# Preparing a small table of weights for a graph attention kernel: four one-row products become one turn and sixteen full-array turns, with other fillers and another order

### What does this kernel compute?

```python
def reference(x, adj, ...):                     # x: 32 x 256 nodes x 256
    h = relu(layernorm(x))
    x = x + L0(h, adj, ...)
    h = relu(layernorm(x))
    return x + L1(h, adj, ...)                  # one head, slope 0.2

def _gat_heads(x, adj, W, a):                   # W_heads: 4 x 256 x 256, a_heads: 4 x 512
    Wh = einsum('bnf,hfo->bhno', x, W)
    f1 = einsum('bhno,ho->bhn', Wh, a[:, :O])
    f2 = einsum('bhno,ho->bhn', Wh, a[:, O:])
    e = f1[:, :, :, None] + f2[:, :, None, :]
    e = where(adj > 0, where(e > 0, e, 0.01 * e), -1e9)
    return einsum('bhnm,bhmo->bhno', softmax(e), Wh)

# L0: heads, elu, a merging layer of the same kind (W_out, a_out), elu,
#     a feed-forward block (w1, b1, w2, b2), layernorm with gamma and beta
```

### Which lines change?

The load of a_heads lands as sixteen rows of 128 on sixteen partitions. TensorE turns these once (turn_a), VectorE copies the 128x16 result out of PSUM (keep_a, the first step of its list), and spread_a then consists of four turns for each head, sixteen in all, each of one column read 128 times over against the identity. The fillers are 7, 2 and 5 products in place of 5, 1 and 5, the second lot between turn_a and the spreads and no longer behind the first turn of x. The order of all engines and the places in PSUM are new, in all stages; some small steps go to another engine (o_hi 2 to ScalarE, a residual to GpSimd, an add_b2 to VectorE and others). VectorE's list has steps of the second graph's statistics between the last folds. The sizes of everything else stay.

```diff
 MERGE_ORDER = ('h1', 'h2', 'h0', 'h3')
-IDLE_PRODUCTS = (5, 1, 5)
+IDLE_PRODUCTS = (7, 2, 5)
...
 TENSOR = {
...
-    "spread_a 2": (1,),
-    "spread_a 1": (2,),
-    "spread_a 0": (3,),
-    "spread_a 3": (4,),
-    "turn_x m1": (5, None, None, None),
-    "keep_clock 1": (6,),
-    "whole 0 1": (7,),
+    "turn_a": (1,),
+    "keep_clock 1": (2,),
+    "spread_a 1": (3,),
+    "spread_a 0": (4,),
+    "spread_a 2": (5,),
+    "spread_a 3": (6,),
+    "turn_x m1": (7, None, None, None),
...
-    "whole 1 1": (9,),
-    "whole 0 0": (10,),
-    "fcol": (11, None, None, None),
-    "row h2": (12, 41, 53, 71),
...
-    "whole 1 0": (17,),
...
+    "whole 0 1": (9,),
+    "whole 1 1": (10,),
+    "whole 0 0": (11,),
+    "fcol": (12, None, None, None),
+    "row h2": (13, 44, 53, 68),
...
+    "whole 1 0": (18,),
...
-    "keep_clock 2": (136,),
...
+    "keep_clock 2": (137,),
...
 VECTOR = {
...
-    "norm_x m1": (6, None, None, None),
-    "fold_heads 0 0": (7,),
-    "norm_x m0": (8, None, None, None),
-    "fold_heads 1 0": (9,),
+    "keep_a": (0,),
...
+    "norm_x m1": (7, None, None, None),
+    "fold_heads 0 0": (8,),
+    "norm_x m0": (9, None, None, None),
...
-    "fold_heads 2 0": (11,),
-    "fold_heads 1 1": (12,),
+    "fold_heads 1 0": (11,),
+    "fold_heads 2 0": (12,),
...
-    "fold_heads 2 1": (14,),
-    "fold_heads 3 1": (15,),
-    "stats x": (None, 16, 20, 46),
-    "aggregate x": (None, 17, 29, 52),
-    "var_eps x": (None, 18, 32, 60),
-    "fcol": (19, None, None, None),
...
+    "stats x": (None, 14, 20, 38),
+    "fold_heads 2 1": (15,),
+    "aggregate x": (None, 16, 21, 56),
+    "fold_heads 1 1": (17,),
+    "var_eps x": (None, 18, 24, 61),
+    "fold_heads 3 1": (19,),
+    "fcol": (22, None, None, None),
...
 PLACE = {
...
-    "spread_a 2": (0,),
-    "spread_a 1": (1,),
-    "spread_a 0": (2,),
-    "spread_a 3": (4,),
-    "turn_x m1": (3, None, None, None),
-    "keep_clock 1": (5,),
...
+    "turn_a": (0,),
+    "keep_clock 1": (1,),
+    "spread_a 1": (0,),
+    "spread_a 0": (1,),
+    "spread_a 2": (2,),
+    "spread_a 3": (3,),
+    "turn_x m1": (4, None, None, None),
...
@@ -512,9 +515,8 @@
         Wl = sb("Wl", [P, K, LW])
 
         fold = sb("fold", [P, K * F + 2 * KH])
-
-        a_rows = sb("a_rows", [P, 2 * D])
-        ones = sb("ones", [P, P])
+        a_rows = sb("a_rows", [4 * H, P])
+        a_cols = sb("a_cols", [P, 4 * H])
 
 
         LATE = {"a_out": 2 * D, "a_last": 2 * O1, "gamma": D, "beta": D}
@@ -525,6 +527,7 @@
         def late_vector(name):
             return late[:, LATE_AT[name]:LATE_AT[name] + LATE[name]]
 
+        ones = sb("ones", [P, P])
         ident = sb("ident", [P, P])
         table_in = sb("table_in", [P, M])
         half_neg = sb("half_neg", [P, M])
@@ -633,6 +636,7 @@
         mask_made, head_folded = done("dve make_mask"), sem("head_folded")
         folded_at = {use: 2 * (i + 1) for i, use in enumerate(use for use in in_order(VECTOR) if use[0] in [f"fold_heads {h} {k}" for h in range(H) for k in range(K)])}
         set_up_dve = sem("set_up_dve")
+        a_turned, a_kept = done("pe turn_a"), done("dve keep_a")
         a_spread = done("pe spread_a")
         folds_split, out_folded, last_folded = sem("folds_split"), sem("out_folded"), sem("last_folded")
 
@@ -652,7 +656,7 @@
             kind, kept = {"rows": ("rows_keep", rows_kept), "turn_x": ("x_lo", hT_lo) if g > 0 else ("whole_x", whole_x_done),
                           "turn_x1": ("x1_keep", h1T_kept), "ffn_up": ("ffn_relu", up_relu), "ffn_down": ("gamma_y", y_gamma),
                           "whole": ("whole_keep", whole_kept), "fcol": ("fcol", fcol_first), "values": ("value_lo", val_lo),
-                          "merge": ("merge_keep", wo_kept), "last_values": ("last_keep", last_kept)}[what]
+                          "merge": ("merge_keep", wo_kept), "last_values": ("last_keep", last_kept), "turn_a": ("keep_a", a_kept)}[what]
             return kept.all(" ".join([kind] + of), g)
 
         def places(name, g):
@@ -1085,7 +1089,7 @@
                 act.wait_ge(*last_made.whole(f"last_values {m}", g))
                 hi_copy(last_vals[g % 2][:, m, :], bank(f"last_values {m}", g)[:, 0:LW], last_kept)
 
-            load(a_rows[0:P:P // H, :], a_heads, loaded_a)
+            load(a_rows[:], a_heads.rearrange("h (r p) -> (h r) p", p=P), loaded_a)
 
             act.wait_ge(constants_made, CONSTANTS)
 
@@ -1107,6 +1111,11 @@
 
             def low_part(src, hi, lo, finished):
                 nc.vector.tensor_tensor(lo, src, hi.bitcast(F32), ALU.subtract).then_inc(finished, 1)
+
+            def keep_a():
+
+                dve.wait_ge(*a_turned.whole("turn_a", 0))
+                nc.vector.tensor_copy(a_cols[:], bank("turn_a", 0)[:, 0:4 * H]).then_inc(a_kept.on["dve"], 1)
 
             def w_hi(i, k):
 
@@ -1466,13 +1475,24 @@
                     ins = nc.tensor.matmul(out_ap, l, r, start=first and i == 0, stop=final and i == 2)
                 return ins
 
+            def turn_a():
+
+                freed(pe, "turn_a", 0)
+                pe.wait_ge(constants_made, CONSTANTS)
+                pe.wait_ge(loaded_a, 16)
+                nc.tensor.transpose(bank("turn_a", 0)[:, 0:4 * H], a_rows[:], ident[0:4 * H, 0:4 * H]).then_inc(a_turned.on["pe"], 1)
+
+            def spread(cols, first, width, to, finished):
+
+                for j in range(width):
+                    last = nc.tensor.transpose(to[:, j * P:(j + 1) * P], cols[:, first + j:first + j + 1].to_broadcast([P, P]), ident[:])
+                last.then_inc(finished.on["pe"], 1)
+
             def spread_a(h):
 
-                quarter = slice(P // H * h, P // H * h + 1)
                 freed(pe, f"spread_a {h}", 0)
-                pe.wait_ge(loaded_a, 16)
-                nc.tensor.matmul(bank(f"spread_a {h}", 0), ones[quarter, :], a_rows[quarter, :], start=True, stop=True
-                                 ).then_inc(a_spread.on["pe"], 1)
+                pe.wait_ge(*a_kept.whole("keep_a", 0))
+                spread(a_cols, 4 * h, 4, bank(f"spread_a {h}", 0), a_spread)
 
             def row(g, n):
 
@@ -1557,8 +1577,6 @@
             def turn_x(g, m=None):
 
                 freed(pe, "turn_x" if m is None else f"turn_x m{m}", g)
-                if g == 0:
-                    pe.wait_ge(constants_made, CONSTANTS)
                 for at in halves_of(m):
                     pe.wait_ge(*xn_done.half("norm_x", g, at))
                     for k in range(K):
```

More of the change, by code:

```diff
@@ new lines @@
+    "whole 1 0": (18,),
+    "values 2": (None, 19, 40, 61),
+    "values 3": (None, 20, 43, 71),
+    "values 5": (None, 21, 39, 60),
+    "values 1": (None, 22, 35, 62),
+    "values 4": (None, 23, 41, 63),
+    "turn h2": (24, 56, 70, 82),
+    "values 0": (None, 25, 45, 66),
+    "turn h3": (26, 42, 77, 91),
+    "attend h2": (27, 59, 74, 95),
+    "turn h1": (31, 38, 64, 93),
+    "attend h3": (33, 47, 83, 99),
+    "turn h0": (34, 48, 73, 84),
+    "attend h1": (36, 46, 72, 96),
+    "attend h0": (37, 57, 79, 86),
@@ new lines @@
+    "merge 1": (51, 80, 88, 102),
+    "merge 0": (52, 75, 89, 103),
+    "row merge": (58, 87, 92, 106),
+    "turn merge": (65, 90, 97, None),
+    "attend merge": (69, 94, 100, None),
+    "ffn_up": (81, 98, 104, None),
+    "ffn_down": (85, 101, 107, None),
+    "turn_x1": (105, 109, 124, None),
+    "last_values 0": (108, 115, 127, 133),
+    "turn merge m0": (None, None, None, 110),
+    "last_values 1": (111, 116, 128, 134),
+    "turn merge m1": (None, None, None, 112),
+    "attend merge m0": (None, None, None, 113),
@@ new lines @@
+    "attend merge m1": (None, None, None, 114),
+    "row last": (117, 118, 132, 135),
+    "ffn_up m0": (None, None, None, 119),
+    "ffn_up m1": (None, None, None, 120),
+    "ffn_down m0": (None, None, None, 121),
+    "ffn_down m1": (None, None, None, 122),
+    "turn last": (123, 126, 136, None),
+    "attend last": (125, 129, 138, None),
+    "turn_x1 m0": (None, None, None, 130),
+    "turn_x1 m1": (None, None, None, 131),
+    "keep_clock 2": (137,),
+    "turn last m1": (None, None, None, 139),
@@ L95 @@
+    "turn last m0": (None, None, None, 140),
+    "attend last m1": (None, None, None, 141),
+    "attend last m0": (None, None, None, 142),
 }
 SCALAR = {
-    "whole_x m1": (0, None, None, None),
-    "w_hi 0 1": (1,),
+    "w_hi 0 1": (0,),
+    "whole_x m1": (1, None, None, None),
     "w_hi 0 0": (2,),
-    "whole_x m0": (3, None, None, None),
+    "w_hi 1 0": (3,),
     "w_hi 1 1": (4,),
-    "w_hi 1 0": (5,),
+    "whole_x m0": (5, None, None, None),
     "whole_keep 0 1": (6,),
-    "whole_keep 0 0": (7,),
@@ L159 @@
[L159 to L167, removed]
+    "whole_keep 1 1": (7,),
+    "whole_keep 0 0": (8,),
+    "scores h2": (9, 53, 72, 92),
+    "x_hi": (None, 10, 30, 69),
@@ new lines @@
+    "scores h3": (11, 28, 83, 106),
+    "o_hi 1": (12,),
+    "scores h0": (13, 35, 61, 101),
+    "exps h2": (14, 62, 80, 99),
```

(133 more changed lines are left out.)

379 lines of the change are left out of this document (112 added, 267 removed).

### What does the profiler show before the change?

The page is one execution under the profiler, slowest core; times in us unless marked ns, Lnnn a source line. Parts: engine busy times, 40 slices in busy tenths (PEclk is TensorE's granted clock), DMA queues, the critical chain, the costliest instruction groups (busy, mean ns, idle before and its releaser), DMA issues.

```text
span 140.0 us, 3015 instructions; the slowest of 8 cores (137.8 to 140.0 us)
## 1 busy us (share of the span) xinstructions
PE 133.0 (95%) x914; PEld 122.6 (88%) x914; DVE 117.4 (84%) x432; ACT 108.6 (78%) x296; POOL 28.4 (20%) x39
## 2 busy tenths in 40 slices
PE   7699899999999999999999999999999999999682
PEld 6178889989999999998999989999989989978481
DVE  0698399999999989899999599797989759998862
ACT  4044399999999999998989899968944387994760
POOL 2345604030197100002000000005033101135000
PEclk9999999999999999999999999999999999999998
DMA  4999876100000000000000000000000000000114
GB/s 113 208 300 311 201 93 81 51 2 0 2 0 5 0 0 0 5 0 2 5 2 0 0 0 5 0 0 0 0 5 0 2 2 0 5 0 0 75 75 150
DMA packets 5062, 5.95 MB, mean 43 GB/s; under 512 B 948, under 2 KB 3380, under 8 KB 5048
## 3 DMA queue, kind: packets, MB, share of 16 engines
q1 hardware_dynamic: 5040, 5.77, 17.1%
q10 hardware_dynamic: 8, 0.01, 0.0%
HBM read 4.73 MB, written 1.05 MB: 41 GB/s over the span
## 4 chain that ended last, share of the span: by engine, by line
PE 87%; DVE 5%; DMA 3%; issue 2%; ACT 1%; POOL 0%; POOLq 0%; DVEq 0%; ACTq 0%
PE ps L1466 41%; PE ps L1510 7%; PE ps L1580 7%; PE ps L1635 5%; PE ps L1538 5%; PE ps L1550 5%; PE ps L1656 4%; PE ps L1491 4%; DMA x_in<-in_x 3%; PE ps L1569 2%; PE ps L1679 2%; PE ps L1531 1%; PE ps L1650 1%; PE ps L1668 1%; DVE stats_x L1238 1%
## 5 line engine op out<-in xcount | busy, mean ns | idle before, releaser
L1466 PE MATMUL ps<-Wo_lo,cat_hi 128*128 128x258 f32 x64 | 18.5, 290 | 0.0
L1466 PE MATMUL ps<-Wo_hi,cat_hi 128*128 128x258 f32 x64 | 18.1, 283 | 0.0
L1466 PE MATMUL ps<-Wo_hi,cat_lo 128*128 128x258 f32 x64 | 18.1, 282 | 0.0
L968 ACT ACTIVATE work<-work,row_min_h 128x256 f32<-128x256 f32 x32 | 16.4, 538 | 0.4 <-DVE row_min_h L1262 0.4
L1002 ACT ACTIVATE work<-ps 128x512 f32<-128x512 f32 (+1 forms) x21 | 12.2, 581 | 4.2 <-PE ps L1538 3.0
L1303 DVE SCALAR_TENSOR_TENSOR work<-work,ps 128x512 f32<-128x512 f32 (+1 forms) x21 | 13.6, 653 | 0.9 <-ACT work L1008 0.8
L1466 PE MATMUL ps<-probsT_lo,val_hi 128*128 128x256 f32 x48 | 14.3, 298 | 0.0
L1262 DVE CUSTOM_DVE_ANT_0 work<-work,mask_first 128x256 f32<-128x256 f32 x36 | 13.6, 418 | 0.3 <-ACT work L961 0.3
L961 ACT ACTIVATE work<-ps,fcol_heads 128x256 f32<-128x256 f32 x32 | 13.4, 495 | 0.5 <-PE ps L1491 0.5
L1466 PE MATMUL ps<-probsT_hi,val_lo 128*128 128x256 f32 x48 | 13.4, 279 | 0.0
L1466 PE MATMUL ps<-probsT_hi,val_hi 128*128 128x256 f32 x48 | 13.4, 279 | 0.0
(11 more groups left out here) (152 smaller groups left out, 398.5 us busy)
## 6 DMA issues: line engine op xcount, KB each, us to landing
x_in<-in_x SPq DMA_DIRECT2D x4, 256.0 KB, 6.8
work<-in_L_gnn_W_heads SPq DMA_DIRECT2D x4, 256.0 KB, 5.4
work<-in_L_gnn_W_out SPq DMA_DIRECT2D x3, 256.0 KB, 7.5
out<-x_in SPq DMA_DIRECT2D x3, 256.0 KB, 2.0
adj_sb<-in_adj SPq DMA_DIRECT2D x1, 256.0 KB, 7.3
y_centred<-in_L_gnn_W_out SPq DMA_DIRECT2D x1, 256.0 KB, 9.3
late<-in_L_gnn_a_out SPq DMA_DIRECT2D x1, 256.0 KB, 9.4
Wu<-in_L_gnn_w SPq DMA_DIRECT2D x1, 256.0 KB, 8.1
```

What stands on the lines that cost most here:

```text
L968: nc.scalar.activation(probs_of(n, g)[:, m, :], probs_of(n, g)[:, m, :], ACT.Exp, scale=-1.0, bias=row_min[n][:, g, m:m + 1], accum_out=ro ...
L1466: ins = nc.tensor.matmul(out_ap, l, r, start=first and i == 0, stop=final and i == 2)
```

### What were the times without the change?

| | before |
|---|---|
| timed, median of 3 runs (lowest to highest) | 141.35 us (141.03 to 141.45) |
| the profiled execution's own time | 141.81 us |
| its span on the slowest core (core 6) | 140.0 us |
| spans of cores 0 to 7 | 137.8, 139.2, 138.7, 138.2, 138.4, 138.4, 140.0, 138.7 us |
| granted TensorE clock, cores 0 to 7 | 1.0, 0.996, 1.0, 1.0, 1.0, 1.0, 0.997, 1.0 |
| busy share of the span: TensorE, VectorE, ScalarE, GpSimd | 95%, 84%, 78%, 20% |
| chain of work that ended last, by engine | TensorE 87%, VectorE 5%, DMA 3%, issue 2%, ScalarE 1% |

### What did the forecast say?

The prediction took TensorE to bound the kernel (87% of the chain). A gain of 1.1 us from the start, with the new order of later stages even within 0.7 us, gave 140.2 us, range 138.8 to 141.7 us.

### Faster or slower?

Run time went up by 2.5%.

The kernel became slower. The median of all its executions is 145.16 us against 141.35 us before. Disturbed executions, which are longer (most of them with one die at a lower clock), are left out of every ratio here: the others took 144.31 to 145.16 us after and 140.95 to 141.45 us before, a ratio of 1.0246 with a 95% interval of 1.0221 to 1.0272. The forecast was 140.2 us.

The account below looks back on a forecast made before the run.

Parts of the forecast that it names:

- The start: First 16 us: TensorE's pace doubles between 5 and 8 us; fcol near 14.3 us, 1.7 us won on core 6.
- Two small terms on the way: Before fcol: first turn of x between 7.1 and 8.8 us; VectorE's folds end near 14.0 us, not 12.41.
- The slowest core becomes a typical one: Whole span: the slowest core, 140.0 us, becomes a typical one at 138.8 us; counted as 1.1 us gained.
- The new order taken for even, give or take 0.7 us: All later stages: their new order neither gains nor costs, give or take 0.7 us.
- The strongest way to the other side: Start: pace doubles only after the spreads, which take 3.5 us on every core; end 1 us later, 142.2 us.

### Why was the prediction wrong?

**The main cause.** The kernel became slower because of the new order of the steps between fcol (the products of the first graph with the folds) and the first product of the merging layer. TensorE comes there to steps that wait for VectorE, which isn't as far yet, in part because VectorE itself stands at steps that wait for late loads. That stretch takes 33.23 us in place of 30.55 us on the mean of the cores, 2.68 of the 3.20 us by which the span grew. With the new order alone, the old start kept, the kernel took 1.017 (1.0144 to 1.0195) times the time before. The rest is the last store, which lands later because TensorE's list has become longer (0.90 us). The better start gives back 0.45 us.

**The start: right.** The forecast had TensorE's pace double early, between 5 and 8 us with full-array products from 0.98 us on; by the distance between like products it doubled at 3.9 to 6.9 us (128x128 products from 213 to 109 ns), where before it had at 9.3 to 12.9 us (128x256 products from 427 to 216 ns). It had fcol near 14.3 us on every core; it was 13.60 to 14.86 us, mean 14.07, and 2.33 us earlier on core 6, which had been slowest (forecast: 1.7 us). Two small terms on the way were too large: on core 6 the first turn of x came at 6.87 us, as before, where 7.1 to 8.8 us had been forecast, and VectorE's folds ended near 13.4 us in place of 14.0. With the new start alone, in the old order, the first merge product came 0.70 us earlier than before (44.37 against 45.07 us).

**The slowest core becomes a typical one: right in kind, and hidden.** The forecast had the gain of the start on the slowest core alone, 1.1 us. Before, fcol started between 13.56 and 15.93 us and core 6 carried the maximum. With the new start in the old order, and its fillers made wider but fewer, the slowest span was 138.5 us in place of 140.0, and the time was 0.9931 (0.9911 to 0.9952) of that before. That is about what had been forecast for the whole change, 1.1 us less, and shows that this part of the sum was sized well. In the kernel after two other terms cover it.

**The new order taken for even, give or take 0.7 us: the step that failed.** The prediction put the new order of all later stages at nothing without having read a row of them. It was worth +2.7 us between fcol and the first merge product. From the first product of the second graph's values to the first merge product TensorE does the very same 172 products in both kernels (25.86 us before, 27.85 us after). Products of one kind follow each other at the same distance (mostly 109, 158 and 216 ns by kind, in both), so it isn't work but waiting. The waits of TensorE between 18 and 47 us, on core 7 and on core 2 of after (before shows none of this size on core 0):

```profile
PE ps L1475 <- DVE hT_lo L1332: 1.5, 1, 1.5
PE ps L1530 <- DVE probsT_lo L1113: 0.6, 1, 0.6
```

```profile
PE ps L1530 <- DVE val_lo L1113: 1.0, 1, 1.0
PE ps L1530 <- DVE probsT_lo L1113: 0.5, 1, 0.5
PE ps L1587 <- DVE xn L1398: 0.2, 1, 0.2
```

All of them end with VectorE. Two things can be told apart.

*1. The new order itself, without any wait for a load (1.5 to 2.0 us).* With the new order alone, on the five cores where VectorE waited for no load, the stretch from fcol to the merge took 1.47 us more than before (32.02 against 30.55 us). With the two steps that wait for loads moved back in the kernel after, VectorE waited for no load on any core, and it took 1.97 us more.

Where this arises shows at one step of TensorE, turn h3 of the second graph near 40 us. It writes into the PSUM bank that VectorE's step turn_lo h1 must have read out first, into probsT_lo. Core 0 before and, below it, after; in each the step of VectorE, the turn and the first merge product:

```profile
37.73 0.68 DVE L1109 TENSOR_TENSOR probsT_lo<-ps,probsT_hi 128x512 fp32r<-128x512 f32 x1
...
39.24 0.60 PE L1510 MATMUL ps<-ident,work 128*128 128x128 f32 x4
...
44.17 0.36 PE L1466 MATMUL ps<-Wo_lo,cat_hi 128*128 128x258 f32 x1
```

```profile
38.96 0.68 DVE L1113 TENSOR_TENSOR probsT_lo<-ps,probsT_hi 128x512 fp32r<-128x512 f32 x1
...
39.69 0.66 PE L1530 MATMUL ps<-ident,work 128*128 128x128 f32 x4 [0.53 <-DVE probsT_lo L1113]
...
46.18 0.36 PE L1475 MATMUL ps<-Wo_lo,cat_hi 128*128 128x258 f32 x1
```

Before, the bank was free 0.83 us early on every core; from the turn to the first merge product TensorE had 42 products, in 4.93 us. In TensorE's new list the turn stands eight products earlier: there are 50 from it to the merge, in 6.45 to 6.50 us, 1.5 us more. But it doesn't start earlier. TensorE stands idle for 0.53 to 0.59 us ahead of it on every core, since turn_lo h1 isn't done, and it starts 1.1 us later behind fcol than before. These two parts make up the 2.68 us.

VectorE has not been given more work ahead of turn_lo h1. Its list now has the clips h1, h2 and h3 of the first graph there, all ScalarE's before, with elus h1 and a split of the folds, but scale h0, elus h3 and a value_lo are no longer ahead of it. From its copy of fcol to turn_lo h1 it is busy for 23.05 us after and 23.17 us before. What it lacks is room: before, it stood idle for 0.04 us on this way, after for 1.98 us, 1.63 of them for loads. How the 1.5 to 2.0 us divide between TensorE's own new order and the new orders of VectorE and ScalarE was not separated.

A part of VectorE's busy time is work that takes longer than usual. In the kernel after, and on all cores, one of these clips takes 1.4 us where its neighbours take 0.4, as GpSimd runs a row of products at that time; core 7 of after, VectorE and below it GpSimd:

```profile
37.33 0.44 DVE L1305 TENSOR_SCALAR work<-work 128x512 f32<-128x512 f32 x1
...
38.83 1.43 DVE L1305 TENSOR_SCALAR work<-work 128x512 f32<-128x512 f32 x1
40.18 0.68 DVE L1113 TENSOR_TENSOR probsT_lo<-ps,probsT_hi 128x512 fp32r<-128x512 f32 x1
...
43.05 1.32 DVE L1320 CAST cat_hi<-work 128x512 fp32r<-128x512 f32 x1
```

```profile
37.45 3.85 POOL L846 TENSOR_TENSOR Wo_lo<-work,Wo_hi 128x512 fp32r<-128x512 f32 x3
...
42.80 1.30 POOL L846 TENSOR_TENSOR cat_lo<-work,cat_hi 128x512 fp32r<-128x512 f32 x1 [0.36 <-ACT cat_hi L916]
```

The clip of 1.43 us and the cast of 1.32 us are 1.0 and 0.9 us over the 0.42 us of their kind when GpSimd is idle. Such excess adds up to about 2.1 us a core between fcol and the first merge product after, and to about 1.4 us before; the cast, which makes the difference, comes behind turn_lo h1. The trace shows how the two lie to each other: the second product of GpSimd's row starts at 38.77 us, 0.06 us before the long clip, and lasts 1.20 us; the clip ends 0.28 us behind it, and the cast ends 0.28 us behind GpSimd's product of 1.30 us. On all eight cores both distances are 0.28 to 0.29 us. What makes VectorE's instruction last so long no trace shows. What one such collision costs TensorE is a different matter: with the clip placed behind turn_lo h1, where it took 0.83 us, the kernel took 1.0233 (1.0207 to 1.0259) times the time before, first merge product at 47.28 us in place of 47.30. The long clip ahead of turn_lo h1 is thus not by itself what the 2.68 us hang on, though the collisions as a whole stayed nearly as they were (VectorE busy for 30.11 us in place of 30.18), and what they cost together no run shows.

*2. Two steps in VectorE's list wait for late loads (0.7 us measured, 1.6 us at most).* The sixth fold_out (a part of the folding of the merging layer's vector a_out into its matrix) now stands ahead of x_lo, the step that splits the second graph's turned rows for its values, and needs a_out, which lands at 16.1 to 18.6 us. Core 7, VectorE's timeline and the TensorE row that follows from it:

```profile
18.68 0.43 DVE L1148 CUSTOM_DVE_ANT_0 x1n<-y_centred,late 128x256 f32<-128x256 f32 x1 [2.11 <-DMA late<-in_L_gnn_a_out]
...
19.37 0.68 DVE L1332 SCALAR_TENSOR_TENSOR hT_lo<-ps,hT_hi 128x512 fp32r<-128x512 f32 x1
```

```profile
20.20 0.40 PE L1475 MATMUL ps<-Wv_lo,hT_hi 128*128 128x344 f32 x1 [1.46 <-DVE hT_lo L1332]
```

The other is the statistics of the fourth graph, which need the last rows of x and stood eight places later before. The two replace each other. With the fold_out alone moved back, the statistics waited up to 2.59 us and the ratio stayed at 1.0267 (1.0233 to 1.0301); with the statistics alone moved back, the fold_out waited up to 3.05 us, and the ratio was 1.0275 (1.0203 to 1.0348); with both moved back it was 1.0202 (1.0155 to 1.0250), and the stretch took 32.52 us in place of 33.23. These 0.71 us are the lower end, since VectorE then waited 0.5 us for ScalarE at x_lo. The upper end is what VectorE waits for loads in the kernel after, 1.63 us a core: from core to core the stretch grows by about as much as this wait (0.43 us and 32.00 us on core 5, 3.08 and 34.64 us on core 6). The shares of the two parts are known only so far. The better start seems to make the waits longer, as VectorE comes to these steps earlier and the loads don't: with the old start they were 0.79 us a core, and a_out landed at 17.8 us on the mean of the cores, against 17.6 us after.

**The last store: not foreseen (0.90 us).** TensorE's list has 15 instruction pairs more, 929 products in place of 914. Before, seven packets of 16,384 bytes arrive on the instruction queue 8 of each core, one about every 120 products, the seventh behind 817 to 840 of them. After, an eighth comes at 137.8 to 143.1 us, beside or behind the last store, and takes 0.9 to 1.9 us. On the six cores where it comes during the store, the store's data are through 2.04 to 3.29 us after its issue; on the two where it comes later, and on all cores before, 1.39 to 1.44 us. In the profiled executions the eighth packet came on no core with 911 or 914 products, on two of eight with 919, and on five to eight of eight with 929. So no fixed length of the list is shown from which it comes. That the packet is the cause is shown by taking it away: with the new start in the old order the kernel took 0.9986 (0.9971 to 1.0001) of the time before and the end came 3.03 us behind VectorE's last instruction; with the same filler columns in wider products, 911 products in all, there were seven packets on every core, the last store's data were through in 1.39 to 1.43 us, that distance was 2.28 us, and the ratio was 0.9931 (0.9911 to 0.9952).

**The strongest way to the other side: another one came.** The prediction named a late doubling of the pace as the way to 142.2 us. The pace doubled early. The time was lost in the stretch of which the prediction had read no row, from 16 to 47 us, though the page and the trace before could have warned: TensorE made up 87% of the chain, so any order that made it wait was a loss, and VectorE had no room there (busy for 29.20 of the 29.55 us from 1 us behind fcol to the first merge product).

### What carries over to other kernels?

A new order for engines that run fixed lists is a change of its own and must be priced like one: take the stretch in which the second engine is also full (here VectorE, 29.20 of 29.55 us) and ask, for each step on which the bounding engine waits, how early it is done and how much sooner the new list needs it (here 0.83 us early, and needed eight products sooner). A step that waits for a load stops everything behind it in its list (VectorE stood here for up to 2.11 us at the sixth fold_out), and an earlier start brings the list to it sooner, while the load keeps its time (here 17.6 us against 17.8). Moving such steps back took the waits away; that this shortens the whole time is likely and not shown clear of the noise. Count the instructions of the longest list when filler is added: wide filler products cost the same time as narrow ones with fewer instructions (3.35 us for four of 448 columns and for fourteen of 128), and with 911 products in place of 929 no code packet came near the last store.

### What did the runs show of the hardware?

- On six cores of the kernel after, a single code packet of 16,384 bytes beside the last store of 128 KB went with a later end of its data, 2.04 to 3.29 us after the issue in place of 1.4 us. Which DMA engine carried the packet, and which ended last, was not traced.
- TensorE's granted clock fell to 0.50 for 3.4 us in the middle of the kernel, from 21.7 to 25.1 us, after it had been busy for 1.76 us between 17 and 21 us, on core 3 of the kernel after with the fourth graph's statistics moved back; and for as long from 135.0 to 136.4 us on, on five cores, when the five last fillers were taken out.
- VectorE instructions of 0.42 us took 1.31 to 1.44 us in the kernel after, where GpSimd's instruction of 1.18 to 1.30 us had started 0.04 to 0.26 us ahead of them. With the clip moved to another place, where GpSimd's had started 0.65 us ahead, the clip took 0.83 us.
